# A state-space scan's transition taken by blocks, its side work reordered, and two smaller changes

### What is the reference?

```python
xz = h @ W_in                      # h: normed, modulated, permuted; 256 -> 2 x 512
xm, z = jnp.split(xz, 2, axis=-1)
xc = causal_conv(xm, conv_w) + conv_b          # 4 taps along the steps
xm = silu(xc)
dtr, Bm, Cm = jnp.split(xm @ W_xp, [64, 80], axis=-1)
dt = softplus(dtr @ W_dt + b_dt)
A = -exp(A_log)                                # 512 x 16
def step(hst, inp):
    dt_t, B_t, C_t, x_t = inp
    hst = hst * exp(dt_t[:, :, None] * A) + (dt_t * x_t)[:, :, None] * B_t[:, None, :]
    return hst, einsum('bds,bs->bd', hst, C_t)
y = (ys + xm * D_param) * silu(z) @ W_out
```

### What does the change do?

In the transition silu of chunk 0 is taken by blocks, each block's logarithm follows its exponential, and VectorE adds and multiplies block by block. `FIRST` has dt's products ahead of most of z, and u2 and u3 of chunk 1 near the end; VectorE moves u3 after its first two items. In all chunks the second read of a u product (first tap and bias) comes out of the bank, not out of the copy, and the bank is free after both; of dt's products the absolute value is taken first, with a semaphore of its own, and the bank is free after Relu. The four products of B and C stand in one slot (20) in place of two (20, 21). The attention's mask ring has eight slots.

```diff
--- before.py
+++ after.py
@@ -51,7 +51,7 @@
 EPS = 1e-5
 XRING = 10
 AHEAD = 2
-MRING = 4
+MRING = 8
 STAGES = 11
 X_STAGE, Y_STAGE, X1_STAGE = 1, 5, 8
 FIN = 8
@@ -268,7 +268,7 @@
         s_carried = sem("conv_carry_copied")
         s_tapmul = sem("conv_tap_products_gpsimd")
         s_tapadd = sem("conv_taps_added_gpsimd")
-        s_tap0 = sem("conv_first_tap")
+        s_abs = sem("softplus_abs")
         s_xs, s_zs = sem("xs_ready"), sem("zs_ready")
         s_softexp, s_dt = sem("softplus_steps"), sem("dt_ready")
         s_dtxT = sem("dt_times_x")
@@ -308,7 +308,7 @@
             return tuple(start + s for s in slots)
 
         SLOTS = {"dtr": at(B1, 13, 14), "out1": at(B3, 9, 10, 11), "dt0": at(B1, 18), "z0": at(B1, 16, 17),
-                 "bcT": at(B1, 20, 21), "dt1": at(B1, 23), "bc": at(B1, 24, 25), "z1": at(B1, 28, 29),
+                 "bcT": at(B1, 20), "dt1": at(B1, 23), "bc": at(B1, 24, 25), "z1": at(B1, 28, 29),
                  "dt2": at(B1, 27), "z2": at(B1, 32, 33), "dt3": at(B1, 31), "z3": at(B1, 35, 36),
                  "h0": at(0, 38), "h1": at(0, 39), "u0": at(0, 43, 44), "u1": at(0, 46, 48), "u2": at(0, 50, 52),
                  "u3": at(0, 54, 55), "out0": at(B2, 60, 61, 63),
@@ -324,8 +324,8 @@
         ROWS = {"out1": B3 + 12, "out0": B3 + 0}
         BODIES = range(CHUNKS + 1)
         FIRST = [(0, "h0"), (0, "h1"), (0, "u0"), (0, "u1"), (0, "u2"), (0, "u3"), (1, "h0"), (1, "h1"), (1, "u0"),
-                 (1, "u1"), (0, "z0"), (0, "z1"), (0, "dtr"), (0, "dt0"), (0, "dt1"), (1, "u2"), (0, "dt2"), (0, "bcT"),
-                 (0, "dt3"), (1, "u3"), (0, "bc"), (0, "z2"), (0, "z3"), (0, "x0"), (0, "x1")]
+                 (1, "u1"), (0, "z0"), (0, "dtr"), (0, "dt0"), (0, "dt1"), (0, "z1"), (0, "dt2"), (0, "bcT"), (0, "z2"),
+                 (0, "dt3"), (0, "bc"), (0, "z3"), (1, "u2"), (0, "x0"), (0, "x1"), (1, "u3")]
         FIRST_SIDES = [(k, job) for k, job in FIRST if job[0] != "z"]
         BY_VECTOR = [(k, job) for k, job in FIRST if (k, job) in ((1, "u2"), (1, "u3")) or job[0] == "z"]
 
@@ -630,7 +630,7 @@
                 x = xs[k % 2][:, m, :]
                 if step == 0:
                     if j == 0:
-                        gp.wait_ge(s_tap0, k * CB + m + 1)
+                        moved(gp, k, f"u{m}")
                     reached(gp, s_tapadd, done)
                     apart(gp)
                     gp.tensor_scalar(tap[:, :], raw[:, m, j * P:j * P + TOK], taps[:, m, j:j + 1], 1.0,
@@ -771,7 +771,7 @@
                         mm = pe.matmul(side[g * DTR:(g + 1) * DTR, :], w_xp[:, m, 0:DTR], x[:, m, :],
                                        start=(piece == 0), stop=(piece == pieces - 1), skip_group_check=True)
                 elif kind == "bcT":
-                    for g in (2 * piece, 2 * piece + 1):
+                    for g in range(CB):
                         mm = pe.matmul(side[g * 2 * DS:(g + 1) * 2 * DS, :], w_xp[:, g, DTR:DTR + 2 * DS],
                                        x[:, g, :], start=True, stop=True, tile_position=(0, g * 2 * DS))
                 elif kind == "bc":
@@ -846,7 +846,11 @@
                         act.wait_ge(s_carry0, b + 1)
                     elif b == 0:
                         act.wait_ge(s_carried, max(k, 1))
-                    ins = act.activation(raw[:, b, (TAPS - 1) * P:], side[:, :], ACT.Copy)
+                    act.activation(raw[:, b, (TAPS - 1) * P:], side[:, :], ACT.Copy)
+                    if b == 0:
+                        reached(act, s_skip, (k - 1) * T)
+                    ins = act.activation(xs[k % 2][:, b, :], side[:, :], ACT.Identity,
+                                         scale=taps[:, b, TAPS - 1:TAPS], bias=conv_bias[:, b:b + 1])
                 elif kind == "dtr":
                     ins = act.activation(dtrT[:, :], side[:, :], ACT.Copy)
                 elif kind == "bcT":
@@ -857,20 +861,15 @@
                 elif kind == "dt":
                     if b == 0:
                         reached(act, s_decay, (k - 1) * BLOCKS * GROUP * CB)
-                    act.activation(dtT[k % 2][:, b, :], side[:, :], ACT.Relu, bias=dt_bias[:, b:b + 1])
-                    ins = act.activation(tmp[:, b, :], side[:, :], ACT.Abs, bias=dt_bias[:, b:b + 1])
+                    act.activation(tmp[:, b, :], side[:, :], ACT.Abs, bias=dt_bias[:, b:b + 1]).then_inc(s_abs, 1)
+                    ins = act.activation(dtT[k % 2][:, b, :], side[:, :], ACT.Relu, bias=dt_bias[:, b:b + 1])
                 ins.then_inc(s_side_moved[side_turn(k, job)[0]], 1)
-                if kind == "u":
-
-                    moved(act, k, job)
-                    if b == 0:
-                        reached(act, s_skip, (k - 1) * T)
-                    act.activation(xs[k % 2][:, b, :], raw[:, b, (TAPS - 1) * P:], ACT.Identity,
-                                   scale=taps[:, b, TAPS - 1:TAPS], bias=conv_bias[:, b:b + 1]).then_inc(s_tap0, 1)
                 if kind == "dt":
-
-                    moved(act, k, job)
+                    act.wait_ge(s_abs, k * CB + b + 1)
                     act.activation(tmp[:, b, :], tmp[:, b, :], ACT.Exp, scale=-1.0).then_inc(s_softexp, 1)
+                    if k == 0:
+                        act.wait_ge(s_softexp, b + 1)
+                        act.activation(tmp[:, b, :], tmp[:, b, :], ACT.Ln, bias=1.0).then_inc(s_log0, 1)
 
             def scale_state(c, i):
 
@@ -881,6 +880,13 @@
 
             def silu_x(k):
 
+                if k == 0:
+                    for m in range(CB):
+                        x = xs[0][:, m, :]
+                        act.wait_ge(s_tapadd, (m + 1) * (TAPS - 1))
+                        ins = act.activation(x, x, ACT.Silu)
+                    ins.then_inc(s_xs, 1)
+                    return
                 taps_added(act, k)
                 x = xs[k % 2][:, :, :].rearrange("p a b -> p (a b)")
                 act.activation(x, x, ACT.Silu).then_inc(s_xs, 1)
@@ -946,9 +952,6 @@
                     act.activation(decay_rate[:, :, :], decay_rate[:, :, :], ACT.Copy, scale=-1.0).then_inc(s_prep_a, 1)
                 if (k, job) not in BY_VECTOR and job[0] != "x":
                     move(k, job)
-            for m in range(CB):
-                act.wait_ge(s_softexp, m + 1)
-                act.activation(tmp[:, m, :], tmp[:, m, :], ACT.Ln, bias=1.0).then_inc(s_log0, 1)
             act.wait_ge(s_prep_a, 2)
             for e in range(GROUP * CB):
                 make_decay(0, 0, e)
@@ -1023,6 +1026,7 @@
                     feed_state(c, i + 1)
                 if (c, i) == (0, 0):
                     copy_x(0, 1)
+                    first_move(1, "u3")
                 for s in (i, i + 1):
                     for job in ROWS:
                         k = chunk_at(c, s, ROWS[job])
@@ -1044,7 +1048,7 @@
             def first_taps(k, m, s_added):
 
                 x = xs[k][:, m, :]
-                ve.wait_ge(s_tap0, k * CB + m + 1)
+                moved(ve, k, f"u{m}")
                 for j in range(TAPS - 1):
                     done = m * (TAPS - 1) + j
                     reached(ve, s_added, done)
@@ -1064,21 +1068,18 @@
                     ve.tensor_copy(zs[k][:, b, :], side[:, :]).then_inc(s_z0, 1)
                 else:
                     ve.wait_ge(s_carry0, b + 1)
-                    ve.tensor_copy(raw[:, b, (TAPS - 1) * P:], side[:, :])\
+                    ve.tensor_copy(raw[:, b, (TAPS - 1) * P:], side[:, :])
+                    ve.tensor_scalar(xs[k][:, b, :], side[:, :], taps[:, b, TAPS - 1:TAPS],
+                                     conv_bias[:, b:b + 1], ALU.mult, ALU.add)\
                         .then_inc(s_side_moved[side_turn(k, job)[0]], 1)
-                    moved(ve, k, job)
-                    ve.tensor_scalar(xs[k][:, b, :], raw[:, b, (TAPS - 1) * P:], taps[:, b, TAPS - 1:TAPS],
-                                     conv_bias[:, b:b + 1], ALU.mult, ALU.add).then_inc(s_tap0, 1)
-
-            def first_softplus():
-
-                for m in range(CB):
-                    v = dtT[0][:, m, :]
-                    ve.wait_ge(s_log0, m + 1)
-                    ve.tensor_tensor(v, v, tmp[:, m, :], ALU.add).then_inc(s_dt, 1)
-                for m in range(CB):
-                    ve.wait_ge(s_dt, m + 1)
-                    ve.tensor_tensor(tmp[:, m, :], dtT[0][:, m, :], xs[0][:, m, :], ALU.mult).then_inc(s_dtxT, 1)
+
+            def first_softplus(m):
+
+                v = dtT[0][:, m, :]
+                ve.wait_ge(s_log0, m + 1)
+                ve.tensor_tensor(v, v, tmp[:, m, :], ALU.add).then_inc(s_dt, 1)
+                ve.wait_ge(s_dt, m + 1)
+                ve.tensor_tensor(tmp[:, m, :], dtT[0][:, m, :], xs[0][:, m, :], ALU.mult).then_inc(s_dtxT, 1)
 
             first_modulation()
             for m in range(CB):
@@ -1087,13 +1088,16 @@
                     first_carry(m)
             for m in range(HALF, CB):
                 first_carry(m)
-            for k, job in BY_VECTOR:
```

(16 more changed lines are left out.)

### What did one profiled run look like?

The page is one execution under the profiler, slowest core; times in us unless marked ns, Lnnn a source line. Parts: engine busy times, 40 slices in busy tenths (PEclk is TensorE's granted clock), DMA queues, the critical chain, the costliest instruction groups (busy, mean ns, idle before and its releaser), DMA issues. The chain is left out here.

```text
span 1965.2 us, 43163 instructions
## 1 busy us (share of the span) xinstructions
PE 1834.1 (93%) x12641; PEld 1426.2 (73%) x12641; DVE 1803.8 (92%) x3561; ACT 1732.2 (88%) x4073; POOL 1659.0 (84%) x1867
## 2 busy tenths in 40 slices
PE   6999999996899999999999999999999999999973
PEld 4666666663578878787878888787878888787873
DVE  4999999994899999999999999999999999999997
ACT  3777777773999999999999999999999999999981
POOL 3677777785689999999999999999999999998681
PEclk8999999998999999999999999999999999999997
DMA  6122222212000000000000000000000000001274
GB/s 173 54 76 73 71 76 67 77 56 75 1 12 12 12 12 18 7 17 18 12 12 12 12 12 17 7 18 18 12 12 12 12 12 12 12 7 50 66 230 182
DMA packets 71482, 80.82 MB, mean 41 GB/s; under 512 B 12243, under 2 KB 63699, under 8 KB 69204
## 3 DMA queue, kind: packets, MB, share of 16 engines
q1 hardware_dynamic: 69024, 70.67, 11.4%
q10 hardware_dynamic: 2228, 7.41, 1.0%
HBM read 44.46 MB, written 33.59 MB: 40 GB/s over the span
## 5 line engine op out<-in xcount | busy, mean ns | idle before, releaser
L832 ACT ACTIVATE decay<-dtT,decay_rate 128x256 f32<-128x256 f32 x2048 | 870.9, 498 | 0.5
L708 PE MATMUL bank<-ident,decay 128*128 128x128 f32 x4096 | 612.6, 273 | 30.3 <-DVE state L980 12.6
L723 PEld LDWEIGHTS bank<-ident,scaled 128*128 128x128 f32 x3496 | 414.5, 141 | 182.2 <-issue 136.1
L708 PEld LDWEIGHTS bank<-ident,decay 128*128 128x128 f32 x4096 | 478.5, 142 | 87.9 <-issue 47.0
L723 PE MATMUL bank<-ident,scaled 128*128 128x128 f32 x3496 | 529.6, 274 | 1.1 <-POOL scaled L616 0.2
L970 DVE TENSOR_TENSOR bank<-bank,fresh 128x512 f32<-128x512 f32 x512 | 336.8, 689 | 32.7 <-PE bank L708 31.6
L970 DVE TENSOR_TENSOR bank<-bank,state 128x512 f32<-128x512 f32 x512 | 337.1, 690 | 24.3 <-PE bank L708 24.3
L980 DVE SCALAR_TENSOR_TENSOR fresh<-dtx,bc,bank 128x512 f32<-128x512 f32 x512 | 356.9, 737 | 0.0
L980 DVE SCALAR_TENSOR_TENSOR state<-dtx,bc,bank 128x512 f32<-128x512 f32 x512 | 356.9, 737 | 0.0
L616 POOL TENSOR_SCALAR scaled<-state,bc 128x512 f32<-128x512 f32 x378 | 260.0, 694 | 63.8 <-DVE state L980 39.2
L616 POOL TENSOR_SCALAR scaled<-fresh,bc 128x512 f32<-128x512 f32 x381 | 263.6, 694 | 34.7 <-DVE fresh L980 22.4
(11 more groups left out here) (164 smaller groups left out, 3172.2 us busy)
## 6 DMA issues: line engine op xcount, KB each, us to landing
xt<-in_x_dram SPq DMA_DIRECT2D x64, 128.0 KB, 2.6
resid<-x SPq DMA_DIRECT2D x64, 128.0 KB, 2.6
normed<-xh SPq DMA_DIRECT2D x64, 128.0 KB, 2.8
fin_r<-resid SPq DMA_DIRECT2D x8, 1024.0 KB, 4.9
xg<-normed SPq DMA_DIRECT2D x60, 128.0 KB, 2.1
ssm_out<-yo SPq DMA_DIRECT2D x30, 256.0 KB, 2.0
tap_bcT<-ssm_out SPq DMA_DIRECT2D x44, 128.0 KB, 2.3
mneg<-mask_rows SPq DMA_DIRECT2D x64, 64.0 KB, 2.8
```

The lines of the kernel that those rows point to most:

```text
L708: mm = pe.transpose(dec_bank[i % DECAY_BANKS][:, m * P:(m + 1) * P], decay[:, i // BLOCK % 2, n % GROUP, m, t % HALF * P:(t % HALF + 1) * ...
L723: mm = pe.matmul(y_bank[t % HALF][:, m * P:(m + 1) * P], scaled[:, i % RING, m * P:(m + 1) * P], ident[:, :], is_transpose=True, start=Fal ...
L832: act.activation(decay[:, block % 2, e // CB, m, :], dtT[c % 2][:, m, half * HTOK:(half + 1) * HTOK], ACT.Exp, scale=decay_rate[:, m, n:n ...
```

### How fast was the old version?

| | before |
|---|---|
| median of 3 runs | 1968.82 us (1967.66 to 1969.59) |
| profiled execution | 1967.15 us, span 1965.2 us |
| busy TensorE / VectorE / ScalarE / GpSimd | 1834.1 / 1803.8 / 1732.2 / 1659.0 us |
| of 530 to 617 us, busy TensorE / VectorE / ScalarE / GpSimd | 85.10 / 83.33 / 86.11 / 81.09 us of 87.00 |
| attention ends, scan's first item begins | about 460 us, 513.05 us |

### Did it help?

Run time went down by 1.8%.

The changed kernel takes 1933.43 us (median of 4, 1931.84 to 1934.56); the kernel before took 1969.2 us (median of 4) beside it. The ratio is 0.9819, 95% interval 0.9802 to 0.9836: faster by 1.8%, 35.8 us by the medians, where 10 us were forecast.

A forecast was written before the change was run, and what follows sets the result against it. The prediction took ScalarE to set the scan's pace, with a gain also in the transition before it: 1968.8 - 2.6 (transition) - 7 (scan) = about 1959 us, range 1953 to 1965.5.

The forecast's parts named there:

- 2.6 us in the transition: Before the scan: ScalarE's blockwise silu and logarithms, with dt's products ahead of z, bring the first decay about 2.6 us earlier.
- 7 us from ScalarE in the scan: Scan: of 10.6 us saved on ScalarE, two thirds arrive, as GpSimd and TensorE are nearly full: 7 us.
- move nothing that ends a wait: Attention's mask slots and the scan's B and C products: claimed to end no wait; no gain counted.
- The mask slots: Attention layer's mask ring: claimed to move nothing that ends a wait; no gain counted.
- B and C's products: TensorE's products in the scan: claimed to move nothing that ends a wait; no gain counted.
- ScalarE is the limit: Scan: ScalarE sets the pace, as VectorE waits 55.9 us for turned decays and ScalarE's longest sum of waits is 13.4 us.
- 0.13 us for a dt block: Scan, ScalarE: with Abs first, Exp's wait goes; 0.13 us x 4 blocks x 15 chunks = 7.8 us.
- 0.05 us for a u pair: Scan, ScalarE: u pairs lose their wait, an estimated 0.05 us each, 2.8 us in 14 chunks.
- VectorE's side: Transition: VectorE ready some 4 us earlier, but moves u2 and u3 before its first items take back 1.4 us; 2.6 us counted.
- The bank held over both reads: Transition: u moves hold their bank over both reads, giving back about 0.7 us before dtr's products.
- The strongest way to slower, GpSimd's late taps: u2's later move delays GpSimd's taps; TensorE, then VectorE stall some 5 us, scan gives nothing: 1973 us; slower 0.04.

### Why the predicted gain was too small

The forecast was 1959 us from 2.6 us in the transition and 7 us from ScalarE in the scan; 1933.43 us were measured. The two parts of which it said that they "move nothing that ends a wait" brought most of the gain, and that sentence is the step that failed. The main cause is these two: with only the mask ring lengthened the kernel took 1954.22 us in place of 1969.16 us (ratio 0.9921, 0.9896 to 0.9946), and in its trace the attention layer ended 10.1 us earlier; with only B and C's products brought together it took 1958.85 us in place of 1968.34 us (ratio 0.9953, 0.9935 to 0.9971), and in its trace the scan was 10.0 us shorter. Together they are 20.1 of the 32.6 us that the spans of the two traces differ by, and 24.4 of 35.8 us by the medians. By the medians the parts add up: 14.9 us for the ring, 18.7 us for the three parts of the scan in one kernel and 2.6 us for the transition's order make 36.2 us.

**The mask slots were taken as worth nothing: wrong, 10.1 us by the trace, 14.9 us by the medians.** The forecast looked at who waits for a mask. VectorE hardly does: one wait of 5.9 us at the start. But the mask load waits for its slot, 267.2 us in all, and everything behind it in SyncE's order waits too, among it the store that empties GpSimd's two row buffers. Issued late and landing a median of 2.8 us later, it cost GpSimd 53.9 us of waiting in the attention layer. Only a part of that reached the end: with eight slots this wait was 0.2 us, but GpSimd's wait for VectorE grew from 27.9 to 55.7 us. With four slots kept and that one store issued ahead of the mask load, the kernel took 1955.39 us, as good as with eight slots (1954.22 us). The Trainium skill, "DMA: Bandwidth & Descriptors", section on the anatomy of one DMA, says that DMA engines do not wait on semaphores and that any such wait happens on the issuing sequencer before dispatch. The trace agrees: SyncE's four transfers of an iteration were issued 0.43 to 0.48 us apart, and the next mask load 4.85 us after the last of them. SyncE's waiting itself did not shrink with eight slots (its waits for VectorE came to 296.7 us in place of 295.2 us); what changed is which store stands behind it.

**B and C's products were taken as worth nothing: wrong, 10.0 us.** They look like the same eight instructions in one slot or in two. But each product fills 32 of the 128 columns of the array, at a column position of its own, and in these traces such products share their time when nothing stands between them: two cost TensorE 0.98 us, four 0.99 us. In two slots a chunk pays twice. The trace of before already had both forms: 1.05 us for four instructions in the scan, and 1.07 us for all eight in the transition, where they were neighbours. With all four in one slot but a state's sum between the pairs, each pair took 0.98 us again and the kernel as long as before (ratio 1.0007, 0.9993 to 1.0021). The Trainium skill, "TensorE: Matmul & The Clock Gate", Part 3 on packing small matmuls, says that the array can be addressed in 32 by 32 tiles and run several matmuls at once. These rows bear that out for column tiles of full height.

**"ScalarE is the limit" of the scan: half right.** The forecast inferred it from ScalarE's small waits, and the table of busy times ahead of it, 530 to 617 us, had ScalarE above TensorE. But that stretch is the scan's first period; in the next ones, from 632 to 810 us, TensorE was busy for 88.5 and ScalarE for 87.0 to 87.5 of each 89.0 us, and taking 0.98 us of work from TensorE took 0.7 us from the period. Taking time from ScalarE alone helped little. 0.20 us less for each of 56 u moves shortened the scan by 2.3 of 11.2 us; nearly all the rest, 8.8 us, came back as a longer wait of ScalarE for GpSimd's taps (22.2 in place of 13.4 us). 0.15 us less for each of 60 dt blocks gave 2.1 of 9 us, and 5.0 us came back in the same place. With the products brought together instead, that wait fell to 9.4 us. Why the taps are not done earlier was not isolated. In one kernel all three parts shortened the scan by 17.7 us, 3.3 us more than the three runs alone. That fits a chunk in which the engine that sets the pace changes from stretch to stretch, so that room on one lets the others' gain through; how the 3.3 us divide among the engines was not isolated.

**The sizes on ScalarE.** The forecast had 0.13 us for a dt block and guessed 0.05 us for a u pair; the traces give 0.15 and 0.20 us. The u pair, from its start to the next decay, fell from 1.34 to 1.14 us, as both its wait and the time of the second read became shorter. The gross sum is 20.2 us, not 10.6 us, and the forecast let 7 us arrive; of the 20.2 us 4.4 us arrive without the products' change (the sum of the two parts, each alone). So the 7 us were wrong in both factors, the gross too small and the share too large for these two parts alone. In the kernel with all three parts, what is left beside the products' 10.0 us is 7.7 us; that this is near the forecast's 7 us is luck: a gross sum of half the size met a share of two thirds, where 0.38 was measured.

**The transition: right.** 2.6 us were forecast; with only the transition's order changed the stretch from the first u move to the first decay fell by 2.78 us, and the kernel took 1964.86 us in place of 1967.44 us; in the changed kernel the stretch fell by 2.85 us. VectorE's side came as forecast too: counted from the first u move, in the changed kernel its first item begins 4.28 us earlier (some 4 us were forecast) and its second only 2.96 us earlier, as the move of u3 stands between them (1.3 us; 1.4 us were forecast for both moves). The bank held over both reads was put at 0.7 us given back; with the u moves alone the transition grew by 0.56 us.

**The strongest way to slower, GpSimd's late taps: not seen.** The fear was that the later move of u2 holds GpSimd's taps, which stand ahead of its first scaling of a state, for some 5 us. GpSimd did begin these taps at the changed kernel's 497.70 us and its first scaling right behind them at 504.24 us. But with only the transition's order changed, the first silu of z came 3.2 us earlier after the first u move, and from the first silu of z to the last the time was as before within 0.1 us: nothing was lost.

### What carries over to other kernels?

An in-order queue, as SyncE's here, passes a wait on to all that is behind it: of a ring that is "long enough", ask not who waits for its data but what stands behind the load that waits for a free slot. Products that fill only part of the array belong side by side: compare the time of two and of four of them in the trace before counting instructions. And where two engines were both above 95% busy, a saving on ScalarE alone was worth about a fifth of its size and one on TensorE alone about two thirds, while together they brought more than the sum. So look at busy times in a whole period of the steady part, find where a saved microsecond comes back as a wait, and price the parts of such a change together and not only one by one.

### What did the runs show of the hardware that was not expected?

Matmuls of 32 columns at different column positions over all 128 rows, f32 with 512 moving columns, cost the same for four neighbours (0.99 us) as for two (0.98 us) and nearly as much as one 128-column product (0.86 us from start to start in the same stretch, at 882.14 us after). With one other group between the pairs, the four instructions of a state's sum, each pair cost 0.98 us again.

ScalarE's copy of a 128x512 bank had 0.48 us to the next start when an independent operation followed, and 0.61 to 0.62 us when the next one waited for it. The second read of the u product had 0.66 us to the next start from the bank and 0.72 us from the copy.
